# Merged 64-row matmul runs, exponentials bounded on GpSimd, and the 102nd largest of 1024 found from two halves of paired columns

**Profiler page.** How to read it: one execution, slowest core, us unless ns; L and a number is a source line. 1 busy time by engine, 2 the same in 40 slices (tenths; PEclk the granted TensorE clock), 3 DMA queues, 4 the chain that set the end, 5 groups by cost and what they waited for, 6 DMA issues and landing times.

```text
span 1442.2 us, 30402 instructions
## 1 busy us (share of the span) xinstructions
PE 1353.0 (94%) x10380; PEld 983.5 (68%) x10380; DVE 1263.2 (88%) x1906; ACT 651.0 (45%) x1916; POOL 733.2 (51%) x840
## 2 busy tenths in 40 slices
PE   4776589999999999999999999999999999999996
PEld 2332267777777777777777777777777777777775
DVE  7898998989898989999998999899999989897542
ACT  4366644444434444444444444444444444444452
POOL 4004745564645556465556464554646455646454
PEclk9899799999999999999999999999999999999998
DMA  9160000000000000000000000000000000000000
GB/s 319 70 208 0 8 1 9 1 12 1 11 0 4 7 4 7 4 7 0 11 0 11 0 11 0 4 7 4 7 4 7 0 11 0 7 1 5 2 5 4
DMA packets 20915, 27.87 MB, mean 19 GB/s; under 512 B 2854, under 2 KB 18906, under 8 KB 19852
## 3 DMA queue, kind: packets, MB, share of 16 engines
q1 hardware_dynamic: 20876, 27.36, 5.7%
HBM read 23.16 MB, written 4.19 MB: 19 GB/s over the span
## 4 chain that ended last, share of the span: by engine, by line
PE 68%; DVE 16%; issue 7%; POOL 6%; ACT 1%; DMA 1%; DVEq 0%; POOLq 0%; SPq 0%; ACTq 0%
PE bank L512 59%; PE bank L666 3%; DVE zbuf L1147 2%; DVE top L1150 2%; DVE zbuf L1158 2%; DVE arena L1441 2%; PE bank L771 2%; DVE norm L1179 1%; PE bank L535 1%; PE bank L685 1%; DVE arena L1265 1%; PE bank L690 1%; POOL arena L1724 1%; POOL w_f L1649 1%; POOL norm L1618 1%
## 5 line engine op out<-in xcount | busy, mean ns | idle before, releaser
L865 ACT ACTIVATE arena<-bank 128x512 f32<-128x512 f32 (+3 forms) x400 | 230.6, 610 | 391.4 <-PE bank L771 302.3
L512 PE MATMUL bank<-arena 128*128 128x128 f32 (+3 forms) x3072 | 395.6, 284 | 0.7 <-ACT arena L865 0.2
L512 PE MATMUL bank<-w_f,x_f 128*128 128x512 f16 x1536 | 357.8, 381 | 4.8 <-POOL w_f L1649 3.1
L512 PEld LDWEIGHTS bank<-arena 128*128 128x128 f32 (+2 forms) x3072 | 327.6, 182 | 42.5 <-issue 20.9
L1150 DVE MAX8 top<-zbuf 128x8 f32<-128x1024 f32 x208 | 254.0, 1221 | 10.0 <-DVE zbuf L1147 2.8
L512 PEld LDWEIGHTS bank<-w_f,x_f 128*128 128x128 f16 x1536 | 143.1, 99 | 169.6 <-issue 12.6
L1147 DVE MATCH_REPLACE8 zbuf<-top,zbuf 128x1024 f32<-128x1024 f32 x192 | 232.1, 1209 | 0.2
L1712 POOL TENSOR_TENSOR arena<-arena 128x512 f32<-128x512 f32 x64 | 81.6, 1275 | 237.9 <-DVE arena L1441 237.3
L1694 POOL TENSOR_SCALAR small<-small 128x4 f32<-128x4 f32 x64 | 12.4, 194 | 258.2 <-ACT arena L1065 258.2
L1483 DVE RECIPROCAL arena<-csum 128x256 f32<-128x256 f32 x64 | 111.3, 1739 | 0.0
L1091 ACT ACTIVATE arena<-arena,small 128x64 f32<-128x64 f32 x256 | 85.5, 336 | 37.8 <-DVE small L1531 37.8
(11 more groups left out here) (237 smaller groups left out, 2428.9 us busy)
## 6 DMA issues: line engine op xcount, KB each, us to landing
wo<-in_u SPq DMA_DIRECT2D x4, 512.0 KB, 5.7
x_in<-in_u SPq DMA_DIRECT2D x16, 128.0 KB, 2.0
w_f<-in_wqT SPq DMA_DIRECT2D x2, 1024.0 KB, 5.8
w_f<-in_wvT SPq DMA_DIRECT2D x2, 1024.0 KB, 9.9
arena<-in_wkT SPq DMA_DIRECT2D x2, 1024.0 KB, 4.9
xy_scratch<-wo SPq DMA_DIRECT2D x4, 512.0 KB, 10.8
wo<-in_woT SPq DMA_DIRECT2D x1, 2048.0 KB, 8.2
xy_in<-xy_scratch SPq DMA_DIRECT2D x16, 128.0 KB, 2.0
```

Of the source, the lines that this page charges most:

```text
L512: return pe.matmul(o, lhsT, rhs, start=start, stop=stop)
L865: return act.activation(o, i_, ACT.Copy, scale=scale)
```

**Old kernel.**

- time, median of 3 runs: 1444.48 us (1444.18 to 1445.15)
- profiled execution, its own time: 1444.01 us
- span of the profile: 1442.2 us
- TensorE busy (PE): 1353.0 us, 94%
- TensorE weight loads (PEld): 983.5 us, 68%
- VectorE busy (DVE): 1263.2 us, 88%
- ScalarE busy (ACT): 651.0 us, 45%
- GpSimd busy (POOL): 733.2 us, 51%
- TensorE in the stretch from 500 to 800 us: 298.8 of 300 us busy
- VectorE in the stretch from 500 to 800 us: 278.8 of 300 us busy

**Task.**

```python
# layer 0, feed-forward: N = 1024, k = 102
z = x_flat @ ternary_quant(W_syn).T + b_syn
topv, _ = jax.lax.top_k(z, k)
thresh = topv[:, -1:]
hidden = jnp.where(z >= thresh, jax.nn.relu(z), 0.0)
out = hidden @ ternary_quant(W_out).T + b_out
...
# layer 1, attention: 16 heads, DK = DV = 128, M = 64
s = hs @ Ws1.T @ Ws2.T + bs2
s = jnp.clip(s, -CLAMP, CLAMP)
z = jax.lax.cumlogsumexp(s, axis=2)
es = jnp.exp(s)
enz = jnp.exp(-z)
A = jnp.where(mask, jnp.einsum('bhtd,bhjd->bhtj', q, k) * scale, 0.0)
ok = enz * jnp.einsum('bhtj,bhjm->bhtm', A, es)
qv = jax.nn.softmax(ok, axis=-1)
W2 = jnp.where(mask, jnp.einsum('bhtm,bhjm->bhtj', qv * enz, es), 0.0)
o = jnp.einsum('bhtj,bhjd->bhtd', W2, v)
o_n = o * jax.lax.rsqrt(jnp.mean(o * o, axis=-1, keepdims=True) + EPS) * g_norm_weight
return (o_n * (g * jax.nn.sigmoid(g))).reshape(B, T, H * DV) @ Wo.T
# layer 1, feed-forward: 256 -> 688 -> 256
h = jax.nn.silu(gate) * up
return _ghost_linear(h, down_idx, lut)
```

**Patch.** Four things are changed. (1) The products of pT with the state s_v, with 64-row operands, go right behind the w2 products, which have 64-row operands too, and now open the accumulation in the upper halves of banks 6 and 7; the products of wm with v add to them later. The es with v products for the state's update move up behind wm with v. (2) The last block of w_down is multiplied with all 128 rows, the rows behind the 48 real ones set to zero once, in place of 48. (3) ScalarE takes the exponential straight from the projection's bank, and GpSimd bounds the result by exp(-32) and exp(32), in place of VectorE's clip ahead of it. (4) The threshold: the columns n and n + 512 are paired; the larger of each pair go to one half and the smaller to the other. Of the larger, 13 rounds of eight are taken in order, of the smaller 7 rounds; each pass covers 512 columns, 38 passes in all, alternating between the halves. The 102nd largest is the largest of the minima of both sorted lists, paired in opposite order (and the 102nd of the larger). The passes are spread over the steps in another order, and two layer-0 pieces, l0_xnT and l0_hidden, move by some places.

```diff
+ES_MIN, ES_MAX = float(np.exp(np.float32(-CLAMP))), float(np.exp(np.float32(CLAMP)))
...
-N_TOP = 2 * ROUNDS
+PAIR_ROUNDS = (TOPK // 2 + 7) // 8
+TOP_ORDER = []
+for _m in range(2 * ROUNDS - 1):
+    TOP_ORDER += [(_list, _m) for _list, _rounds in enumerate((ROUNDS, PAIR_ROUNDS)) if _m < 2 * _rounds - 1]
+TOP_SKIP = (TOPK - 1 - TOPK // 2) // 8 - 1
+TOP_PASSES = len(TOP_ORDER)
+N_TOP = TOP_PASSES + 3
 LUT_PARTS = ((0, KD * INTER), (KD * INTER, KD * INTER), (2 * KD * INTER, KI * D))
 
 F_PARTS = ((P, 0, 0, 3 * P, 0), (P, 1, 0, 2 * P, 3), (LAST, 1, 2 * P, P, KI - 1))
 V_F = 2 * len(F_PARTS)
 
-TOP_OF = {2: (0, 7), 3: (7, 15), 0: (15, 23), 1: (23, N_TOP - 1)}
-TOP_FIRST = 8
+TOP_OF = {2: (0, 13), 3: (13, 26), 0: (26, TOP_PASSES), 1: (TOP_PASSES, TOP_PASSES)}
+TOP_FIRST = 12
...
-        top8 = sb("top8", [P, 2, 8])
+        tops = [sb("top_greater", [P, 8 * (ROUNDS - TOP_SKIP)]), sb("top_lesser", [P, 8 * PAIR_ROUNDS])]
...
-                    unit(pe, c_es, i, g)
+                    unit(pe, g_es, i, g)
...
-                        r = P if c < KI - 1 else LAST
-                        ins = mm(bank[:, 2, 0:D], f_th[0:r, c, :], w_down[0:r, c, :], False, False)
+                        ins = mm(bank[:, 2, 0:D], f_th[:, c, :], w_down[:, c, :], False, False)
...
-                        ins = mm(bank[:, 6 - h % 2, q * P:(q + 1) * P], esT[lo:lo + M, p1 % 2, q * P:(q + 1) * P], pT[lo:lo + M, q * P:(q + 1) * P], True, True)
+                        mm(bank[:, 6 - h % 2, q * P:(q + 1) * P], esT[lo:lo + M, p1 % 2, q * P:(q + 1) * P], pT[lo:lo + M, q * P:(q + 1) * P], True, True)
+
+                    unit(pe, v_s2, i, g - 1 - GROUPS)
+                    if g == 1:
+                        reached(pe, reset_v, i, 1, 1)
+                    if now:
+                        unit(pe, v_sg, i, g)
+                    for h in range(GH):
+                        lo, q = (h % 2) * M, h // 2
+                        ins = mm(bank[:, 6 + h % 2, 256 + q * P:256 + (q + 1) * P], pT[lo:lo + M, q * P:(q + 1) * P], s_v[lo:lo + M, 2 * p1 + q, :], q == 0, False)
                     ins.then_inc(p_w2, 1)
...
                     unit(pe, v_w2, i, g - 1)
-                    unit(pe, v_s2, i, g - 1 - GROUPS)
-                    if g == 1:
-                        reached(pe, reset_v, i, 1, 1)
-                    if now:
-                        unit(pe, v_sg, i, g)
                     for h in range(GH):
                         q, w = h // 2, slot(h) * P
-                        mm(bank[:, 6 + h % 2, q * P:(q + 1) * P], wm[:, w:w + P], v_sb[:, p1 % 2, h * P:(h + 1) * P], q == 0, False)
+                        ins = mm(bank[:, 6 + h % 2, 256 + q * P:256 + (q + 1) * P], wm[:, w:w + P], v_sb[:, p1 % 2, h * P:(h + 1) * P], False, q == 1)
+                    ins.then_inc(p_o, 1)
+                if prv:
+
                     for h in range(GH):
                         lo, q = (h % 2) * M, h // 2
-                        ins = mm(bank[:, 6 + h % 2, q * P:(q + 1) * P], pT[lo:lo + M, q * P:(q + 1) * P], s_v[lo:lo + M, 2 * p1 + q, :], False, q == 1)
-                    ins.then_inc(p_o, 1)
+                        ins = mm(bank[lo:lo + M, 5, q * P:(q + 1) * P], es[:, p1 % 2, h * M:(h + 1) * M], v_sb[:, p1 % 2, h * P:(h + 1) * P], True, True)
+                    ins.then_inc(p_s2, 1)
                 if prv2:
 
                     unit(pe, c_ogT, i, g - 2)
...
                     mm(bank[:, 3, 0:256], s_f16[:], ws2[:, n1 * 256:(n1 + 1) * 256], True, True).then_inc(p_s, 1)
-                if prv:
-
-                    for h in range(GH):
-                        lo, q = (h % 2) * M, h // 2
-                        ins = mm(bank[lo:lo + M, 5, q * P:(q + 1) * P], es[:, p1 % 2, h * M:(h + 1) * M], v_sb[:, p1 % 2, h * P:(h + 1) * P], True, True)
-                    ins.then_inc(p_s2, 1)
...
-                    if g == 0 and tile2:
-                        unit(pe, v_s2, i, g - 1)
-                        l0_xnT(i + 2)
...
+                    if g == 0 and tile2:
+                        unit(pe, v_s2, i, g - 1)
+                        l0_xnT(i + 2)
...
-                    copy(o_sb, bank[:, 6:8, 0:256]).then_inc(c_o, 1)
+                    copy(o_sb, bank[:, 6:8, 256:512]).then_inc(c_o, 1)
                 if nxt:
 
-                    unit(act, v_sc, i, g + 1)
-                    act.activation(es[:, (g + 1) % 2, :], es[:, (g + 1) % 2, :], ACT.Exp, scale=exp_scale).then_inc(c_es, 1)
+                    unit(act, p_s, i, g + 1)
+                    unit(act, p_s2, i, g - 1)
+                    act.activation(es[:, (g + 1) % 2, :], bank[:, 3, 0:256], ACT.Exp, scale=exp_scale).then_inc(c_es, 1)
                     unit(act, p_v, i, g + 1)
                     unit(act, p_s2, i, g - 1)
                     act.activation(v_sb[:, (g + 1) % 2, :], bank[:, 4, :], ACT.Copy, scale=unscale).then_inc(c_v, 1)
-                    if g == 0 and tile2:
-                        l0_xnT(i + 2)
                     unit(act, p_g, i, g + 1)
                     unit(act, g_osg, i, g - 1)
                     act.activation(sg[:, (g + 1) % 2, :], bank[:, 7, :], ACT.Tanh, scale=half_unscale).then_inc(c_th, 1)
+                    if g == 0 and tile2:
+                        l0_xnT(i + 2)
...
+            def l0_pairs(j):
+
+                reached(dve, z_hT, j, 1, 0)
+                reached(dve, z_sb, j, 2, 2)
+                for n, op in enumerate((ALU.max, ALU.min)):
+                    apart(dve)
+                    tt(zw[:, n * 512:(n + 1) * 512], z[:, 0:512], z[:, 512:1024], op).then_inc(z_pair, 1)
+
             def l0_top(j, steps):
 
                 for n in steps:
-                    r, strike = n // 2, n % 2
-                    if n == 0:
-                        reached(dve, z_sb, j, 2, 2)
+                    which, m = TOP_ORDER[n]
+                    half = zw[:, which * 512:(which + 1) * 512]
+                    r = max(0, m // 2 - TOP_SKIP) if which == 0 else m // 2
+                    top = tops[which][:, 8 * r:8 * r + 8]
+                    if m == 0:
+                        reached(dve, z_pair, j, 2, which + 1)
+                        reached(dve, z_top, j, N_TOP, 0)
                     else:
-                        reached(dve, z_top, j, N_TOP, n)
-                    src = z if r == 0 else zw
-                    if strike:
-                        if n == 1:
-                            reached(dve, z_hT, j, 1, 0)
-                        apart(dve)
-                        dve.match_replace(out=zw, in_to_replace=top8[:, r % 2, :], in_values=src, imm_value=LOW).then_inc(z_top, 1)
+                        reached(dve, z_top, j, N_TOP, TOP_ORDER.index((which, m - 1)) + 1)
+                    apart(dve)
+                    if m % 2:
+                        dve.match_replace(out=half, in_to_replace=top, in_values=half, imm_value=LOW).then_inc(z_top, 1)
                     else:
-                        apart(dve)
-                        dve.max(out=top8[:, r % 2, :], in_=src).then_inc(z_top, 1)
+                        dve.max(out=top, in_=half).then_inc(z_top, 1)
 
             def l0_hidden(j):
 
-                reached(dve, z_top, j, N_TOP, N_TOP - 1)
-                k = TOPK - 8 * (ROUNDS - 1) - 1
-                ts(thr[:], top8[:, (ROUNDS - 1) % 2, k:k + 1], 0.0, None, ALU.max).then_inc(z_top, 1)
+                greater, lesser = tops
+                n, k = TOPK // 2, TOPK - 8 * TOP_SKIP
+                reached(dve, z_top, j, N_TOP, TOP_PASSES)
+                tt(greater[:, k - 1 - n:k - 1], greater[:, k - 1 - n:k - 1], lesser[:, n - 1::-1], ALU.min).then_inc(z_top, 1)
+                reached(dve, z_top, j, N_TOP, TOP_PASSES + 1)
+                dve.tensor_reduce(thr[:], greater[:, k - 1 - n:k], AX.X, ALU.max).then_inc(z_top, 1)
+                reached(dve, z_top, j, N_TOP, TOP_PASSES + 2)
+                ts(thr[:], thr[:], 0.0, None, ALU.max).then_inc(z_top, 1)
                 reached(dve, z_top, j, N_TOP, N_TOP)
                 stt(zw, z, thr[:, 0:1], z, ALU.is_ge, ALU.mult).then_inc(z_hid, 1)
...
+                        l0_pairs(0)
...
-            for n in range(N_TOP - 1):
+            for n in range(2 * ROUNDS - 1):
                 one_hot(LUT + n)
-                l0_top(0, [n])
+                l0_top(0, range(n * TOP_PASSES // (2 * ROUNDS - 1), (n + 1) * TOP_PASSES // (2 * ROUNDS - 1)))
...
+                    l0_pairs(1)
                     w_low(2)
-                l0_top(1, range(2 * part, 2 * part + 2))
+                l0_top(1, range(3 * part, 3 * part + 3))
             l0_norm(0, 3)
             w_low(3)
             x_low(0)
-            l0_top(1, range(6, TOP_FIRST))
+            l0_top(1, range(9, TOP_FIRST))
...
-                if g == 2:
-                    some(1)
...
+                        dve.memset(f_th[:, KI - 1, :], 0.0).then_inc(v_fpad, 1)
...
                 if nxt and g not in (0, 3):
                     next_rope()
-                    some(1)
```

(38 more changed lines are left out.)

**Predicted.** The prediction took TensorE to set the time in the tile loop. Savings of 12 (merged 64-row runs), 2 (w_down), 3 (threshold wait) and 3 us (before the loop) summed to 20, giving 1424.5 us, range 1412 to 1436.

**After the run.** Slower: a run takes 3.9% more time than it did.

The changed kernel is slower: 1499.90 us (median; 1498.69 to 1500.48) against 1444.67 us of the kernel before on the same chip, a ratio of 1.0386 (95% interval 1.0374 to 1.0399), 55 us more.

What follows compares the result with a forecast made beforehand.

Steps and rivals of the forecast that it cites:

- the clamp has slack on GpSimd: Clamp of the exponentials, moved from VectorE to GpSimd: claimed to have slack there, with no cost entered in the sum.
- 6 us for it: VectorE's shorter threshold passes: 3 us in the loop from the threshold wait, some 3 us before the loop.
- The size of a short pass: VectorE's threshold pass over 512 elements: about 0.67 us, 38 of them replacing 25 passes of 1.21 us.
- the 3 us of the prologue: Before the loop, VectorE busy 36.5 of 40 us and TensorE 27.6: some 3 us come off the path.
- The loop's wait for the threshold: TensorE's 4 us wait on VectorE's threshold in the tile loop: most of it removed, 3 us saved.
- 14 us in all: TensorE's shape changes: 12 us from merging s_v with w2 in 64 groups, 2 us from 128-row last w_down product.
- this time comes off the end: Tile loop: TensorE sets the time, waiting almost only 4.0 us for the threshold, so what it spends itself counts.
- the forecast sum of 20: Whole kernel: 12 + 2 + 3 + 3 = 20 us saved, giving 1424.5 us.
- The strongest way to the other side: GpSimd's clamp delays gating and weights; TensorE waits some 0.3 us in 64 groups, about 1458 us; slower 0.06.
- The other half of this way: TensorE's s_v run, moved earlier, needs the gate's buffer sooner; included in the 0.3 us wait per group.

**Why the prediction was wrong.**

**The result.** The change was forecast to save 20 us, 1424.5 us in a range of 1412 to 1436; it took 1499.9 us, 55 us more than the kernel before (1444.7). Two of its parts cost time, GpSimd's bounding of the exponentials and the place of VectorE's short threshold passes, and both by the same mechanism: an engine that was not the busiest got a longer way to the one result that TensorE needs next. In microseconds, with the change's matmuls and short passes throughout:

| the threshold's short passes | bounding on GpSimd | clip on VectorE |
|---|---|---|
| placed as in the change | 1499.9 | 1463.7 |
| moved by some places | 1472.0 | 1418.1 |

The costs do not add up: put alone into the kernel before, the bounding cost 44 us and the passes as placed in the change 40 us, together more than the 55.

**The main cause: GpSimd's bounding.** The prediction said that the clamp has slack on GpSimd, and put its cost at nothing in the sum. This step failed. Taking the bounding out of the change gave back 36 us; with the passes placed well it was 54 us; put alone into the kernel before it cost 44 us. GpSimd is busy only half of the time, but the slack that counts is that of one chain in each group: rotation, gating, probabilities, and then TensorE's transposes. GpSimd's timeline before, in the step of group 3:

```profile
642.07 1.27 POOL L1712 TENSOR_TENSOR arena<-arena 128x512 f32<-128x512 f32 x1 [6.06 <-DVE arena L1441]
643.29 1.27 POOL L1713 TENSOR_TENSOR arena<-arena 128x512 f32<-128x512 f32 x1
644.53 1.27 POOL L1724 TENSOR_TENSOR arena<-arena 128x512 f32<-128x512 f32 x1
645.76 0.73 POOL L1729 TENSOR_TENSOR arena<-arena 128x256 f32<-128x256 f32 x1
646.57 0.61 POOL L1732 TENSOR_TENSOR arena<-arena,small 128x256 f32<-128x256 f32 x1
```

and TensorE's transposes of its result:

```profile
647.76 0.38 PE L685 MATMUL bank<-ident,arena 128*128 128x128 f32 x2
```

The chain takes 5.11 us (642.07 to 647.18), and TensorE transposed its result at 647.76: 0.58 us of slack. The gap repeats from tile to tile and differs by group: 0.58, 1.05 and 4.98 us in three of them, and in the step of group 2, where a layer norm stands in the chain, 0.06 us (628.42 to 628.48):

```profile
627.81 0.61 POOL L1732 TENSOR_TENSOR arena<-arena,small 128x256 f32<-128x256 f32 x1
628.48 0.44 PE L685 MATMUL bank<-ident,arena 128*128 128x128 f32 x2
```

With nothing but the bounding changed, TensorE then waited 1.35 us for the probabilities in the group with 0.06 us, 0.48 in the one with 0.58 (1.50 in a single tile), and in the other two not at all. The step of group 3 after the whole change:

```profile
664.41 1.27 POOL L1728 TENSOR_TENSOR arena<-arena 128x512 f32<-128x512 f32 x1 [6.96 <-DVE arena L1463]
665.64 1.27 POOL L1729 TENSOR_TENSOR arena<-arena 128x512 f32<-128x512 f32 x1
667.00 1.07 POOL L1736 TENSOR_SCALAR arena<-arena 128x256 f32<-128x256 f32 x1
668.05 1.27 POOL L1745 TENSOR_TENSOR arena<-arena 128x512 f32<-128x512 f32 x1
669.27 0.72 POOL L1750 TENSOR_TENSOR arena<-arena 128x256 f32<-128x256 f32 x1
670.07 0.61 POOL L1753 TENSOR_TENSOR arena<-arena,small 128x256 f32<-128x256 f32 x1
```

Now it is 6.27 us (664.41 to 670.68), 1.16 more, with the new instruction (L1736) at 1.07 us the most of it. Counted from the start of the wm with v run (639.62 before, 661.66 after), VectorE's rotation also lets it start 0.30 us later, and TensorE, with less to do, arrives 0.47 us sooner. 1.16 + 0.30 + 0.47 - 0.58 = 1.35 us, and TensorE waited 1.49; its transposes start 0.14 us behind the end of GpSimd's product (670.68 to 670.82). The one other place that was tried for the bounding did not help: behind both products of the probabilities the kernel took 1538.4 us (one execution), with TensorE waiting for the bounded exponentials, which it wants before the probabilities.

**Also forecast wrong: the halved passes have only the threshold's wait to give.** The prediction counted VectorE's busy time and took 6 us for it. The size of a short pass (0.67 us) and the 3 us of the prologue were right, and VectorE's busy time fell by 75 us, the clip's included. The loop's wait for the threshold also went, as forecast. But the passes are filler between urgent instructions, and their bundles grew in time: five short ones (3.1 us) ahead of the masked scores where one long one (1.14 us) stood, four in a row of the same half (3.24 us) ahead of the state's update where two long ones took 2.57. The halved passes alone, placed so, made the kernel before 40 us slower, of which some 15 us went with a lower granted clock of TensorE in seven of the tiles. Moved to other places, with the clip on VectorE, the same passes gave 1418.1 us in place of 1463.7. Which of the bundles costs how much was not tried one by one.

**Right in kind, too small in size, and wrong about the end of the kernel: what TensorE saves.** The prediction took 64-row runs between 128-row runs to cost 0.13 to 0.22 us each, and forecast 14 us in all; the traces show 0.30 us a group for the moved runs together and 0.29 us a tile for w_down's last block, 24 us in all. The Trainium skill says in "TensorEngine Tiling (Array Packing)", under "Key Properties", that changing the tiling mode drains TensorE. This case's trace agrees: the s_v run takes 0.65 us by itself and 0.54 us behind the w2 run of the same shape. The step that failed here is that this time comes off the end. The matmul changes alone took 25 us off TensorE's busy time and 2 us off the kernel (1442.0 against 1444.2 us), because threshold, probabilities and copies came just in time before: TensorE waited for almost nothing and still was not the only bound. With the bounding left out and the short passes moved the kernel gained 26 us (1418.1 us). The moved passes without the new matmul order were not timed; but TensorE of the kernel before waits only 25 us from 175 us to the end, and 8 us from 200 to 1350, so earlier results alone had little to give. That 26 us is near the forecast sum of 20 is in part luck: TensorE's share was 24 us and not 14, and the remaining waits took some of it back.

**The strongest way to the other side** had been named: GpSimd's bounding, in program order, delays gating and the like, and TensorE waits in each group. It was priced at 0.3 us in each of 64 groups, 19 us, and slower was given a chance of 0.06. TensorE's waits for the probabilities were 1.5 us in two of the four groups of a tile, 0.6 in the third and none in the fourth, 49 us in all. The trace of before showed that there was little to spend: 0.06 and 0.58 us of slack in two of the four groups, where GpSimd's products of 128x256 take 0.61 and 0.73 us. That the bounding would take 1.07 us it did not show. The other half of this way, that the earlier s_v run waits for the gate, did not appear: with the matmul changes alone TensorE has no such wait.

**What to carry to other kernels.**

A bottleneck engine with no waits tells nothing of the slack behind it: before work goes to an engine that is half idle, read from the timeline how long before its use each result of that engine lands, in every group and not in one, and compare that gap with the new instruction. Work that fills gaps has to be counted in time between two urgent instructions, not in passes or in busy time, and bundled anew when its pieces change size. Where a saving on the bottleneck brings nothing, look which results came just in time, and make those earlier first.

**What the runs showed of the hardware.**

GpSimd's bounding of 128x256 in place, one input and two constants, takes 1.07 us in all of its 64 executions in the changed kernel (1056 to 1091 ns), while its product of two inputs of the same size (L1750) takes 0.73 us. So one input is not cheaper than two here; the bounding does two operations and the product one, and no run separates the two. Put alone into the kernel before, the bounding took 2.07 us in 13 executions, each beside VectorE's product with the threshold.

The pairing on VectorE, two inputs in SBUF, takes 0.68 us in the shortest and 1.76 us in the longest execution of the same form. In the changed kernel the pair took 2.38 us where GpSimd's rotation ran beside it; in the kernel with the threshold alone, where GpSimd started its rotation later, 1.29 us. The Trainium skill's page "SBUF — State Buffer", under "Who interferes with whom", says that a VectorE instruction with two SBUF inputs contends with a GpSimd instruction that reads SBUF, and that the order of issue decides which of the two blocks. The trace agrees: in the changed kernel GpSimd's rotation starts at 558.04 us, and the pair, started at 557.53, has its second instruction behind it; the longest of them took 1.08 us more than the shortest.

In the kernel with the threshold alone TensorE's granted clock was 0.73 in a 6 us stretch, a mean of time at its two levels (2.4 GHz, which is 1.00, and 1.2 GHz), after it had been busy for 5.62 and 4.98 us of two such stretches, and the step took 1.7 us more. It did so in some tiles only, at the same instructions.
